# A vision tower on one core: roots and tanh to PSUM, one normalisation instead of two, residual sums on TensorE, du pulled on two row tiles

## The edit

The inverse root of a normalisation and the convolution's tanh are written to side instead of SBUF. The first two normalisations become one: from the first one's variance v two inverse roots are taken, one for x and one for x normalised again; x itself (x0) is made on GpSimd. The sums with x0, hx, hA and xf become identity matmuls into the same PSUM sums, and ScalarE copies them out; bn2_s goes into fc2's weights. The second half of du is moved by DMA to partitions 32 away, and the two pulls of a group use two row tiles. Softplus' Exp and Ln take both halves at once. The copies of the last token's delta and du go from GpSimd to ScalarE. The waits for the scratch stores and for the loads of Bt and Ct become separate ones. The turns are set anew.

```diff
-                    act.activation(ln_r[:, :], ln_r[:, :], ACT.Exp, scale=-0.5).then_inc(s[which + "_rstd"], 1)
+                    if name == "ln0":
+                        act.activation(two(ln_sq[:, :]), side[:, :, 0:Q], ACT.Ln, bias=eps_col[:, 4:5], scale=1.001)\
+                            .then_inc(s["pre_log"], 1)
+                        act.wait_ge(s["pre_log"], b * 3 + 2)
+                        act.activation(side[:, :, 0:Q], two(ln_sq[:, :]), ACT.Exp, scale=-0.5).then_inc(s["pre_rstd"], 1)
+                        act.activation(ln_r[:, :], ln_r[:, :], ACT.Exp, scale=-0.5).then_inc(s["pre_rstd"], 1)
+                    else:
+                        act.wait_ge(s[which + "_log"], b * 3 + 3 if which == "pre" else n)
+                        act.activation(side[:, :, 0:Q], two(ln_r[:, :]), ACT.Exp, scale=-0.5)\
+                            .then_inc(s[which + "_rstd"], 1)
...
-                    act.activation(two(th), side[:, :, 0:Q], ACT.Tanh, bias=conv_bh[:, :], scale=0.5)\
+                    act.activation(side[:, :, 0:Q], side[:, :, 0:Q], ACT.Tanh, bias=conv_bh[:, :], scale=0.5)\
...
-                    dve.scalar_tensor_tensor(quarter(u[:, :], h), two(th), 1.0, two(vh), ALU.add, ALU.mult)\
+                    dve.scalar_tensor_tensor(quarter(u[:, :], h), side[:, :, 0:Q], 1.0, two(vh), ALU.add, ALU.mult)\
...
+            def first_ln(b, p):
+                dve.scalar_tensor_tensor(two(h1), two(ln_c[:, :]), w("ln1_g"), side[:, :, 0:Q], ALU.mult, ALU.mult)\
+            def mln_scale(b, p):
+                dve.scalar_tensor_tensor(two(ln_y[:, :]), two(ln_c[:, :]), w("mln_g"), side[:, :, 0:Q], ALU.mult, ALU.mult)\
+                    dve.tensor_tensor(two(to), two(ln_c[:, :]), side[:, :, 0:Q], ALU.mult).then_inc(s["post_done"], 1)
-            ln("ln0", "pre", 0, lambda p: x0[:, p, :])
-            ln("ln1", "pre", 1, lambda p: img(h1), "ln1_g", "ln1_b", 0)
...
+            def x0_scale(b, p):
+                pool.tensor_tensor(x0[:, p, :], ln_c[:, :], ln_r[:, :], ALU.mult).then_inc(s["x0_ready"], 1)
...
-            def x1_sum(b, p):
-                dve.tensor_tensor(two(x1[:, :]), side[:, :, 0:Q], two(x0[:, p, :]), ALU.add).then_inc(s["x1_ready"], 1)
-            def hA_sum(b, p):
-                dve.scalar_tensor_tensor(two(hA), side[:, :, 0:Q], w("bn2_s"), two(hx[:, :]), ALU.mult, ALU.add)\
-                dve.tensor_tensor(fin[:, h * Q:(h + 1) * Q], side[:, 0, 0:Q], hx[:, h * Q:(h + 1) * Q], ALU.add)\
-                pool.tensor_tensor(hx[:, :], hA, xf, ALU.add).then_inc(s["hx2_ready"], 1)
+                act.activation(fin[:, h * Q:(h + 1) * Q], side[:, 0, 0:Q], ACT.Copy).then_inc(s["fin_ready"], 1)
+                act.activation(two(x1[:, :]), side[:, :, 0:Q], ACT.Copy).then_inc(s["x1_ready"], 1)
+                act.activation(two(hA), side[:, :, 0:Q], ACT.Copy).then_inc(s["hA_ready"], 1)
+                for k in range(2):
+                    last = mm(side[:, k, 0:Q], w("ident"), x0[:, p, k * Q:(k + 1) * Q], start=False)
...
+                for k in range(2):
+                    last = mm(side[:, k, 0:Q], w("ident"), hx[:, k * Q:(k + 1) * Q], start=False)
...
+                            for kept in (hA, xf):
+                                mm(side[:, 0, 0:Q], w("ident"), kept[:, h * Q:(h + 1) * Q], start=kept is hA, stop=False)
...
+            def du_move(b, p):
+                act.wait_ge(s["du_ready"], b * 2 + 2)
+                act.dma_start(du[:, p, 0:TH], du_f[:, 0:TH]).then_inc(s["du_moved"], 16)
+                act.dma_start(du[32:128, p, TH:T], du_f[0:96, TH:T]).then_inc(s["du_moved"], 16)
+                act.dma_start(du[0:32, p, TH:T], du_f[96:128, TH:T]).then_inc(s["du_moved"], 16)
...
-                rows = slice(g // 4 * 32, g // 4 * 32 + 32)
+                rows = slice(at * 32, at * 32 + 32)
...
-                            last = pulled(psDU[:, c, :], n // NG, head(du[:, ip, :])[:, c * HI:(c + 1) * HI, :])
+                            last = pulled(psDU[:, c, :], g, (g // 4 + c) % 4, head(du[:, ip, :])[:, c * HI:(c + 1) * HI, :])
...
-                dve.wait_ge(s["bc_in"], (i + 1) * (2 * NG * 16))
+                    if n < NG:
+                        dve.wait_ge(s[f"bc_in{2 * n}"], (i + 1) * 16)
```

More of the change, by code:

```diff
@@ L55 @@
 ONCE = DST - len(BOTH)
[L60 to L76, removed]
+EARLY = """yg:1 tail_U:6 tail_A:1 tail_dBu:3 tail_a:7 tail_ax:2 tail_x:2 tail_z:2 tail_y:9 yg_last:11 proj:13 x1:15
+    hx:11 hx_b:17""".split()
@@ new lines @@
+PRE = """pads:16 turn:16 h_out:19 ln0_c:19 ln0_s:20 ln0_v:24 ln0_r:23 ln0_d:23 ln0_x:23 ln2_c:26 ln2_s:27 ln2_v:31
+    ln2_r:27 ln2_d:27 ln2_a:27 res0:31 res0_t:30 res0_g:30 res1:31 res1_t:33 res1_g:32 cv0_a:35 cv0_b:37
+    cv0_t:39 cv0_u:37 cv1_a:40 cv1_b:40 cv1_t:43 cv1_u:41 v0:44 v0_abs:44 v1:48 v1_abs:46 v_exp:46 v0_rnd:45
+    v0_err:44 v0_log:44 v0_sum:44 v0_du:44 bc0:50 bc0_out:46 v1_rnd:45 v1_err:45 v1_log:45 v1_sum:47
+    v1_du:47 bc1:51 bc1_out:50 bc_keep:51 d_keep:51 dsum:49 du_move:51 s_keep:53 d_last:54""".split()
@@ new lines @@
+LATE = """ln3_c:60 ln3_s:61 ln3_v:61 ln3_r:62 ln3_d:62 f0_a:65 f0_b:67 f0_out:67 dft0:69 dft0_out:68 mix0:70
+    mix0_out:73 fc20:73 fc20_out:75 f1_a:74 f1_b:75 f1_out:76 dft1:79 dft1_out:77 mix1:79 mix1_out:78
+    fc21:79 fc21_out:79 idft:82 hA:83 ln4_c:86 ln4_s:86 ln4_v:88 ln4_r:87 ln4_d:87 logits:90 logits_out:89
+    hid0:91 hid0_out:91 route0:95 hid1:91 hid1_out:93 route1:95 hid2:96 hid2_out:95 route2:95 hid3:97
+    hid3_out:97 route3:95 gelu0:97 pair_exp:98 route4:96 route5:96 comb0:99 comb0_out:100 comb1:101
+    comb1_out:104 pick0:101 gate0:104 pick1:102 gate1:104 pick2:104 gate2:104 pick3:104 gate3:107 acc0_a:109
+    acc0_b:109 fin0:112 hid4:112 hid4_out:114 hid5:118 hid5_out:122 hid6:123 hid6_out:122 hid7:124
+    hid7_out:128 gelu1:133 pick4:130 gate4:134 pick5:136 gate5:135 pick6:137 gate6:136 pick7:137 gate7:137
+    acc1_a:139 acc1_b:142 fin1:143 out_turn:142 out_out:143""".split()
@@ L138, in build @@
         not_last = sb("not_last", [128, BI, L], BF16)
+        center_b = sb("center_b", [128, 1])
+        fc2s = sb("fc2s", [128, CH])
         du = sb("du", [128, 2, T])
@@ L192, in build @@
         s_relu = [h1, room[:, TH:2 * TH]]
-        s_abs = [share("pre", TH), share("pre", TH)]
-        s_exp = [share("pre", TH), th]
-        s_log = [share("pre", TH), vh]
+        du_f = share("pre", T)
+        s_abs = [du_f[:, h * TH:(h + 1) * TH] for h in range(2)]
+        s_exp = [th, vh]
+        s_log2 = share("pre", T)
+        s_log = [s_log2[:, h * TH:(h + 1) * TH] for h in range(2)]
+        s_exp2 = room[:, used["pre"] - 6 * TH:used["pre"] - 4 * TH]
         bc = share("pre", T, 2 * DST)
@@ L291, in build @@
         s = {n: sem(n) for n in names.split()}
-        NPREP = 15
-        LNS = {"pre": 3, "post": 2}
+        NPREP = 16
+        LNS = {"pre": 2, "post": 2}
         NR = 2
-        SCR = 48
         RS = 23
@@ L359, in tile_loads, with dsum_load @@
                              .to_broadcast([GR, DR, T])).then_inc(s[f"delta_in{k}"], 16)
+            def dsum_load(b, p, g):
+                k = g % 2
                 sp.dma_start(dsum_t[:, k, :], dsum_d[p, g * DR:(g + 1) * DR, :].unsqueeze(0)
@@ L375, in iteration @@
                                 sp.wait_ge(s["outT_ready"], i)
-                            sp.wait_ge(s["scratch_set"], (i + 1) * SCR)
-                            sp.wait_ge(s["delta_kept"], i * 2 + 2)
+                            sp.wait_ge(s["bc_set"], (i + 1) * 16)
+                            sp.wait_ge(s["delta_kept"], i * 8 + 8)
+                            sp.wait_ge(s["du_moved"], i * 48 + 48)
                             load(i + 1)
@@ L389, in iteration @@
                         if g + 2 < ND:
-                            tile_loads(i, ip, g + 2)
-                        else:
-                            tile_loads(i + 1, 1 - ip, g + 2 - ND)
+                            delta_load(i, ip, g + 2)
+                            dsum_load(i, ip, g + 2)
+                        else:
+                            sp.wait_ge(s["delta_set"], (i + 2) * 16)
+                            delta_load(i + 1, 1 - ip, g + 2 - ND)
+                            sp.wait_ge(s["dsum_set"], (i + 2) * 16)
+                            dsum_load(i + 1, 1 - ip, g + 2 - ND)
                 if post:
@@ L396, in _ @@
             load(0)
-            sp.wait_ge(s["scratch_set"], SCR)
+            sp.wait_ge(s["bc_set"], 16)
             for k in range(2):
                 bc_load(0, k)
+            sp.wait_ge(s["delta_set"], 16)
             for g in range(2):
-                tile_loads(0, 0, g)
-            for k in range(2, 2 * NG):
+                delta_load(0, 0, g)
+            for k in range(2, 4):
+                bc_load(0, k)
+            sp.wait_ge(s["dsum_set"], 16)
+            for g in range(2):
+                dsum_load(0, 0, g)
+            for k in range(4, 2 * NG):
                 bc_load(0, k)
@@ L409, in _ @@
         def _(pool):
```

(114 more changed lines are left out.)

102 lines of the change are left out of this document (40 added, 62 removed).

## What the kernel has to compute

```python
h = concat([cls_tok, mean_over_hidden(einsum(x, W) + b)])     # (128, 65, 64)
# attention block on layernorm(h):
x = layernorm(h, eps=1e-5)
g = ln(ln(x, ln1_g, ln1_b, eps=1e-3), mln_g, mln_b, eps=1e-3)
xm, res = split(g @ w_in)
xc = silu(causal_conv(xm) + conv_b)
dt, Bm, Cm = split(xc @ w_xproj)
delta = softplus(dt @ w_dt + b_dt)
y = selective_scan(xc, delta, -exp(A_log), Bm, Cm, D)         # 48 states
x = x + (y * silu(res)) @ w_out
f = relu(ln(x) @ fc1_w * bn1_s + bn1_b)
out2 = irfft(complex_mix(rfft(f))) @ fc2_w * bn2_s + bn2_b
h = h + (x + out2)
h = h + moe(layernorm(h))     # 8 experts, top 2; moe adds its tokens to its sum
```

## Where the time went without the edit

| | |
|---|---|
| time, median of 3 | 2329.55 us |
| profiled execution: its own time, its span | 2321.79 us, 2320.0 us |
| busy over the span | PE 1647.8, PEld 771.8, DVE 1749.4, ACT 1404.2, POOL 1702.0 us |
| busy in the 260 us from 910 us | PE 191.34, DVE 213.79, ACT 172.95, POOL 208.36 us |
| chain that ended last | PE 38%, DVE 28%, ACT 15%, issue 11%, POOL 5% |
| mean granted TensorE clock | 0.707 of full speed |

### One profiled run, no edit

One profiled execution on the slowest core, in us unless ns is written; L12 is line 12 of the kernel. 1 busy time (PEld: TensorE's weight loads), 2 busy tenths in 40 slices (PEclk: granted clock), 3 DMA queues, 4 the chain that ended last, 5 costly groups with the idle time before them and its releaser, 6 DMA issues.

```text
span 2320.0 us, 32384 instructions
## 1 busy us (share of the span) xinstructions
PE 1647.8 (71%) x11628; PEld 771.8 (33%) x11628; DVE 1749.4 (75%) x1382; ACT 1404.2 (61%) x1767; POOL 1702.0 (73%) x808
## 2 busy tenths in 40 slices
PE   4376777796777777687776778677776866687674
PEld 3142224252433324242342424333342423142251
DVE  1188887788887887888877887888878887888602
ACT  2376556767477665776576764856667674567422
POOL 0289887987888787887779687887779877887600
PEclk7576557777687767876687867866777766577555
DMA  1522542244333332243422342243422342322000
GB/s 64 135 75 81 131 109 56 81 102 102 79 74 91 93 86 78 81 100 95 106 56 81 89 115 80 56 118 83 107 56 85 99 102 61 80 71 72 24 1 5
DMA packets 64413, 189.02 MB, mean 81 GB/s; under 512 B 14064, under 2 KB 22256, under 8 KB 63984
## 3 DMA queue, kind: packets, MB, share of 16 engines
q1 hardware_dynamic: 61040, 175.08, 30.2%
q10 hardware_dynamic: 3200, 11.72, 1.4%
HBM read 172.93 MB, written 13.84 MB: 81 GB/s over the span
## 4 chain that ended last, share of the span: by engine, by line
PE 38%; DVE 28%; ACT 15%; issue 11%; POOL 5%; DMA 1%; DVEq 0%; SPq 0%; ACTq 0%; POOLq 0%
PE ps L994 38%; DVE xs L971 11%; DVE ps L962 8%; ACT a L709 2%; ACT m L718 2%; DVE ps L971 2%; ACT L543 1%; DVE ps L980 1%; POOL wz L501 1%; DVE room L785 1%; DVE m L983 1%; POOL m L508 1%; ACT ln L545 1%; DMA Ct<-bc_scratch 1%; ACT L592 1%
## 5 line engine op out<-in xcount | busy, mean ns | idle before, releaser
L501 POOL TENSOR_TENSOR wz<-xs,Ct 128x1024 f32<-128x1024 f32 x336 | 746.5, 2222 | 347.6 <-DVE xs L971 293.3
L971 DVE TENSOR_TENSOR_SCAN xs<-a,ps 128x1024 f32<-128x1024 f32 x336 | 768.0, 2286 | 73.6 <-ACT a L709 45.6
L508 POOL TENSOR_TENSOR m<-m,wz 128x1024 f32<-128x1024 f32 x336 | 794.3, 2364 | 38.7 <-ACT m L718 9.0
L718 ACT ACTIVATE m<-dsum_t,eps_col,Ahalf 128x1024 f32<-128x1024 f32 x384 | 474.3, 1235 | 434.7 <-PE ps L994 387.4
L962 DVE TENSOR_TENSOR ps<-ps,Bt 128x1024 f32<-128x1024 f32 x384 | 472.0, 1229 | 142.7 <-PE ps L994 96.0
L994 PE MATMUL ps<-du,pack 32*128 32x512 f32 x512 | 379.2, 877 | 119.0 <-DVE ps L962 105.9
L709 ACT ACTIVATE a<-delta_t,Aneg 128x1008 f32<-128x1008 f32 x384 | 431.0, 1122 | 14.6 <-DMA delta_t<-delta_scratch 11.3
L994 PE MATMUL ps<-m,pack 128*32 128x256 f32 x3072 | 316.3, 503 | 67.0 <-POOL m L508 62.3
L994 PE MATMUL ps<-wz,pack 128*32 128x256 f32 x2688 | 287.4, 511 | 67.1 <-POOL wz L501 66.9
L994 PE MATMUL ps<-room,pack 128*32 128x260 f32 (+5 forms) x992 | 214.5, 550 | 70.4 <-DVE room L792 33.3
L994 PEld LDWEIGHTS ps<-du,pack 32*128 32x128 f32 x512 | 118.3, 255 | 292.0 <-DVE ps L962 153.3
(11 more groups left out here) (158 smaller groups left out, 1720.9 us busy)
## 6 DMA issues: line engine op xcount, KB each, us to landing
delta_t<-delta_scratch SPq DMA_DIRECT2D x128, 520.0 KB, 4.6
dsum_t<-dsum_scratch SPq DMA_DIRECT2D x128, 520.0 KB, 6.3
Bt<-bc_scratch SPq DMA_DIRECT2D x24, 520.0 KB, 7.9
Ct<-bc_scratch SPq DMA_DIRECT2D x24, 520.0 KB, 7.8
room<-x_dram SPq DMA_DIRECT2D x16, 512.0 KB, 7.3
delta_scratch<-room ACTq DMA_DIRECT2D x8, 520.0 KB, 3.9
dsum_scratch<-room ACTq DMA_DIRECT2D x8, 520.0 KB, 2.6
bc_scratch<-room ACTq DMA_DIRECT2D x8, 390.0 KB, 3.3
```

The lines of the kernel that those rows point to most:

```text
L501: pool.tensor_tensor(img(wz[:, p, :], GRID), img(xs[:, p, :], GRID), head(Ct[:, ip, n % NG, :]), ALU.mult).then_inc(s["w_done"], 1)
L508: pool.tensor_tensor(m[:, n % 3, :], m[:, n % 3, :], wz[:, p, :], ALU.mult)\
L718: act.activation(img(m[:, n % 3, :], GRID), head(dsum_t[:, g % 2, :]), ACT.Tanh, scale=Ahalf[:, n:n + 1], bias=eps_col[:, 3:4]).then_inc(s ...
L971: dve.tensor_tensor_scan(to, a[:, p, :, :].rearrange("p e l -> p (e l)"), flat(psX), 0.0, ALU.mult, ALU.add).then_inc(s["x_done"], 1)
```

## On the chip

New time over old: 0.9475, so faster.

The kernel takes 2206.14 us (median of 4 runs, 2203.66 to 2211.62) where it took 2329.68: a ratio of 0.9475, 95% interval 0.9449 to 0.9501, 123.5 us less. The forecast was 2210.

| stretch | before | after | difference |
|---|---|---|---|
| head: up to the first product | 110.9 | 87.9 | -23.0 |
| first iteration | 232.7 | 232.2 | -0.5 |
| six iterations with side work of both neighbours, mean | 265.8 | 252.7 | -13.1 each |
| last iteration, to the end of its last scan | 246.2 | 224.8 | -21.4 |
| tail: behind the last scan | 135.6 | 141.4 | +5.8 |

The account below looks back on a forecast made before the run. VectorE (213.8 us busy) and GpSimd (208.4) share the lead in a 260 us loop window, held back by waits on each other and TensorE. Savings 60 + 36 + 15 + 7 = 118 us from 2329.55 give about 2210 us, range 2140 to 2285.

Parts of the forecast that it names:

- The pull, counted as 60 us of a 96 us wait: Loop, VectorE's wait for TensorE at the product with Bt: overlapping du's pulls on two row tiles saves 60 us.
- way to the other side: ScalarE's added copies and three transfers before a and m stall scan and GpSimd, 4 us an iteration: 2360 us; slower 0.08.
- Most of the 96 us goes: VectorE's loop wait at the product with Bt: halving the 2.96 us pull to 1.5 lets the scan hide it.
- The 3.36 us: Product opening a group of three states: the pull of du holds it up 3.36 us, shown as why VectorE waits.
- PSUM operands, half of VectorE's saved time: VectorE's loop steps: 17.5 + 19.6 us from PSUM operands, about 35 from normalisation and residual sums; half of 72 counted, 36.
- The head, 15 + 7 us: Before the loop: separate waits for Bt and Ct replace one of 27.8 us, counted 15; dropped normalisation 7.

## Review

### Why the prediction was right in its total, and where its steps were off

**The main cause.** The change gives 123.5 us, from 2329.68 to 2206.14. Two parts carry most of it: the two pulls of du on two row tiles, and the inverse roots and the tanh that VectorE reads from PSUM. With both undone in the new kernel it takes 2304.77 us, 98.6 more, and each of the six middle iterations takes 265.1 us, where the old kernel took 265.8 and the new one 252.7: there nothing of the gain is left. Undone singly, the pull costs 70.9 us and the operands 58.4; the sum, 129.3, is above 98.6. So some 31 us (a rough figure, as the 58.4 is) are gained only with both in place. Seen from the kernel with neither, the overlapped pull alone gives 40.3 us and the operands alone 27.7, and both together 98.6.

What makes the two depend on each other is in part open. It isn't GpSimd's wait for VectorE's scan, which adds up: 203.8 us in the new kernel, 243.5 and 242.7 with one of the two undone, 282.5 with both. It shows in GpSimd's waits for TensorE, for ScalarE's m and for VectorE's softplus step, taken together: 103.7 us in the new kernel, 146.4 without the overlapped pull, 110.6 without the operands in PSUM, 114.1 without both.

The other 25 us lie at the ends, as far as the profiled executions show, which are 14.6 us apart here: with both parts undone the first product still starts 19.0 us earlier than in the old kernel and the last iteration is 11.5 us shorter, while the first iteration is 13.9 and the tail 5.9 us longer.

**The pull, counted as 60 us of a 96 us wait: right mechanism, near in size.** The forecast read off the 64-row convolution that products on different row tiles overlap. They do: the pull's busy time fell from 379.2 to 200.3 us with records as long as before. The Trainium skill says the same in "TensorE: Matmul & The Clock Gate", Part 3: small products on different row groups of the array can run at the same time; by that rule the trace agrees, two tiles giving 379.2 / 200.3 = 1.89 times. Put back alone, the single tile costs 70.9 us. Put alone into the old kernel, two tiles give only 38.5 of the 72 us by which VectorE's wait falls there. The forecast held back 36 us for stalls that move on to GpSimd; what took the gain instead was du's move: ScalarE issues it in front of an a, and the scan waits 5.4 us for that a in seven iterations, 37.6 us in all. In the new kernel the scan of that step waits 19.0 us in all. The sum had nothing for it, though the forecast names the three transfers on its way to the other side.

**"Most of the 96 us goes": this step failed.** In the kernel after, VectorE still waits 76.1 us for TensorE at its product of du with Bt, against 96.0. It isn't the pull itself: without the overlap the same kernel waits 162.2, and the old kernel with the overlap 23.8. The new turns put the next block's token embedding, 7.74 us on TensorE, just in front of a pull, and VectorE waits 6.20 us for it in most iterations, 42.2 us in all. With the old turns, where the embedding is three turns earlier (and other stages have moved too), the new kernel waits 28.2 us at that product. The forecast left the turns' effect on TensorE's queue out of the sum.

An average also hid something: 2.96 us was the mean of two kinds of pull. Of the 128 in the trace of before, 63 take 3.78 us at a granted clock of 0.50 (1.2 GHz) and 46 take 1.98 at 1.00 (2.4 GHz). Only the first kind outlasts a scan of 2.29 us, by 1.49, and 30 of VectorE's 52 waits there are of 1.4 to 1.6 us. The 3.36 us that the forecast read as the reason is one of the seven longest: TensorE began that pull only after other products. On two tiles the pull takes 2.08 us at 0.50 and 1.13 at 1.00, both under the scan. Before and after, at a clock of 0.50:

```profile
998.83 3.78 PE L994 MATMUL ps<-du,pack 32*128 32x512 f32 x4
```

```profile
1001.05 2.08 PE L1043 MATMUL ps<-du,pack 32*128 32x512 f32 x4 [6.30 <-DVE ps L1010]
```

**PSUM operands, half of VectorE's saved time: mis-sized.** The inverse roots and the tanh now reach VectorE through PSUM. The forecast had 72 us of VectorE's time saved and counted half. Saved were 59.3: the two kinds of step that it priced gave 37.3, as read from the rows, and the rest 22 where about 35 were counted. What the roots and the tanh should save (17.5 + 19.6 us, and 9.3 for the scaling steps of two normalisations) makes 23 us when halved; undone alone they cost 58.4. VectorE's steps went back to 1597 and 1849 ns from 690 and 689, as forecast, but the price was not only VectorE's 27.6 us of busy time: GpSimd was busy 12.0 us more and waited 38.9 us more for the scan. Halving VectorE's time was the wrong rule: GpSimd lost 51 us, more than VectorE did.

What makes such a step long shows in the kernel before: the same step on two SBUF operands takes 2.19 us beside GpSimd's product and 0.70 in the tail, with GpSimd idle.

```profile
993.56 2.19 DVE L785 TENSOR_TENSOR room<-ln 128x520 f32<-128x520 f32 x1 [1.12 <-ACT ln L548]
...
2258.63 0.70 DVE L785 TENSOR_TENSOR room<-ln 128x520 f32<-128x520 f32 x1 [6.94 <-ACT ln L548]
```

Of the 32 steps of the two kinds, the 28 that ran beside GpSimd's products took 1.23 to 2.71 us, and the four that ran with GpSimd idle 0.70. The Trainium skill, "GPSIMD Engine Reference", section Specifications, has the SBUF interface shared with VectorE and contended by VectorE's instructions with two SBUF inputs; the trace agrees, at 2.19 against 0.70 us.

**The head, 15 + 7 us: right at the first product, two thirds of it kept.** The first product starts 23.0 us earlier (87.92 against 110.91), but the next scans wait for a and Bt, and by the sixth scan 15.8 us are left. At the start of the second iteration the new kernel is 23.5 us ahead again. The separate waits were not undone by themselves, so their share beside the dropped normalisation's stays open.

**The tail, left out: 5.8 us longer.** 141.4 us behind the last scan against 135.6. The cause is open: the kernel after with the pulls back on one row tile runs the same tail in 133.2 us, at a granted clock of 0.63 there against 0.58. The last iteration itself is 21.4 us shorter.

**The way to the other side, 2360 us.** ScalarE with more work in front of a is a real danger, and the turns decide it: with the old turns the new kernel takes 2333.68 us, its ScalarE waiting 111.6 us at x1's copy and the scans 222.2 us for a, where they wait 72.4 with the new ones. The turns are no gain by themselves, though: the old kernel with the new ones (its later stages moved back by 3 turns) takes 2460.68. Here turns and changed stages pay only together; how the 123.5 us would divide with turns fitted to each is open.

So the total came within 4 us partly by luck, as errors cancelled: pull and operands together carry 98.6 us where 60 and 23 were counted, all that else changed (the dropped normalisation, the residual sums, the turns) gave nothing net in the middle of the loop, where half of some 35 was counted, and the tail took some back.

### What to carry to other kernels

Where two engines alternate and neither is full, price a shorter step by the stall that it ends on both, and undo it alone and together with its rival: single prices don't add up. Small-K products that follow each other belong on different row tiles, but count the move that brings an operand there, by the stall that its issue causes. A busy GpSimd is a reason to leave one operand of a VectorE step in PSUM. When stages change length or engine, place them anew: an order kept from the old lengths can cost all of the gain.

### What the runs showed of the hardware

A VectorE step of 520 columns on two SBUF operands takes between 0.70 us (GpSimd idle) and 2.71 us (beside GpSimd's products in the loop), while the same steps with one operand in PSUM stay between 670 and 700 ns, in the loop as in the tail. Two 32-row products side by side left each record's mean duration nearly as it was (868 against 877 ns), so the second one was nearly free: the two together take 1.13 us instead of 1.98 at a granted clock of 1.00, and 2.08 instead of 3.78 at 0.50.
